# Second attention of a vision tower: split one-pass products for the first three key tiles of each batch

## The diff under test

For the key tiles 0, 1 and 2 (NS = 3) of every batch the `float32` product of probabilities and rows becomes three one-pass `float32r` products per half, high by high, high by low and low by high. The high part of the probabilities is a rounding copy on ScalarE behind the exponential, the low part a subtraction on POOL; VectorE makes the high part of the scaled rows and then the low part, where it made the scaled rows in one operation. POOL adds the experts' output of batch u+2 at the end of its turn u instead of that of batch u+1 at its start.

```diff
--- before.py
+++ after.py
@@ -1240,7 +1240,9 @@
     top_n = sb("top_n", [P, TPB])
     sum_s = sb("sum_s", [P, TPB])
     inv_s = sb("inv_s", [P, TPB])
-    NP = 3
+    NP, NS = 3, 3
+    p_hi, p_lo = ([sb(f"{n}{i}", [P, SEQ], F32R) for i in (0, 1)] for n in ("p_hi", "p_lo"))
+    xs_hi, xs_lo = ([sb(f"{n}{i}", [P, P], F32R) for i in (0, 1)] for n in ("xs_hi", "xs_lo"))
     prob = [sb(f"prob{i}", [P, SEQ]) for i in range(NP)]
     xs = [sb(f"xs{i}", [P, P]) for i in range(NP)]
     aT = sb("aT", [P, SEQ])
@@ -1268,7 +1270,7 @@
     o_st = [sem(f"p3_o_st{i}") for i in (0, 1)]
     names = ("gated h2 h20 st0 rs0 nm0 xn0 "
              "st rs nm xc xn x_ps x_hi x_lo k_ps k_hi k_lo "
-             "score top exp inv xs av aT o_ps h3 st_f rs_f nm_f xfc xf hT_ps hT_sb mean "
+             "score top exp p_hi p_lo inv xs_hi xs av aT o_ps h3 st_f rs_f nm_f xfc xf hT_ps hT_sb mean "
              "r_ps lg ex gate y_ps out").split()
     S = {n: sem("p3_did_" + n) for n in names}
     yt_t = m.yt_dram[0:TILES * P, :].rearrange("(b c p) d -> b p c d", b=B, p=P)
@@ -1350,13 +1352,25 @@
             need(pool, S["hT_ps"], 2 * u)
             normal(xf, h3[u % 2], rs_f, nm1_f, "xfc", "xf", 2 * u)
 
+        def low_probs(u, kt):
+
+            i = NS * u + kt
+            pool.wait_ge(S["p_hi"], i + 1)
+            if kt >= 2:
+                pool.wait_ge(S["av"], 8 * u + kt - 1)
+            pool.tensor_tensor(p_lo[kt % 2][:, :], prob[(8 * u + kt) % NP][:, :], p_hi[kt % 2][:, :].bitcast(F32),
+                               ALU.subtract).then_inc(S["p_lo"], 1)
+
+        add_experts(1)
         for u in range(B):
-            if u + 1 < B:
-                add_experts(u + 1)
+            for kt in range(NS):
+                low_probs(u, kt)
             if u + 1 < B:
                 normal_x(u + 1)
             if u > 0:
                 normal_f(u - 1)
+            if u + 2 < B:
+                add_experts(u + 2)
 
     def tensor(pe):
         def scores(u, kt):
@@ -1377,8 +1391,17 @@
 
             if kt == 0:
                 need(pe, S["aT"], 2 * u)
+            pe.wait_ge(S["xs"], 8 * u + kt + 1)
+            if kt < NS:
+                b = kt % 2
+                pe.wait_ge(S["p_lo"], NS * u + kt + 1)
+                for hf in halves:
+                    pe.matmul(half(ps_a, hf), xs_hi[b][:, :], half(p_hi[b], hf), start=(kt == 0), stop=False)
+                    pe.matmul(half(ps_a, hf), xs_hi[b][:, :], half(p_lo[b], hf), start=False, stop=False)
+                    mm = pe.matmul(half(ps_a, hf), xs_lo[b][:, :], half(p_hi[b], hf), start=False, stop=False)
+                mm.then_inc(S["av"], 1)
+                return
             pe.wait_ge(S["exp"], 8 * u + kt + 1)
-            pe.wait_ge(S["xs"], 8 * u + kt + 1)
             for hf in halves:
                 i = (8 * u + kt) % NP
                 mm = pe.matmul(half(ps_a, hf), xs[i][:, :], half(prob[i], hf),
@@ -1500,9 +1523,15 @@
 
         def exp(u, kt):
             need(act, S["av"], 8 * u + kt + 1 - NP)
+            if kt >= NP and kt - NP < NS:
+                act.wait_ge(S["p_lo"], NS * u + kt - NP + 1)
             act.wait_ge(S["top"], 8 * u + kt + 1)
             act.activation(prob[(8 * u + kt) % NP][:, :], ps_s[kt % 2][:, :], ACT.Exp, bias=top_n[:, kt:kt + 1],
                            accum_out=sum_s[:, kt:kt + 1]).then_inc(S["exp"], 1)
+            if kt < NS:
+                act.wait_ge(S["exp"], 8 * u + kt + 1)
+                need(act, S["av"], 8 * u + kt - 1 if kt >= 2 else 8 * (u - 1) + NS)
+                act.activation(p_hi[kt % 2][:, :], prob[(8 * u + kt) % NP][:, :], ACT.Copy).then_inc(S["p_hi"], 1)
 
         def high(dst, s_ps, s_hi, u):
             for hf in halves:
@@ -1580,6 +1609,14 @@
             dve.reciprocal(inv_s[:, kt:kt + 1], sum_s[:, kt:kt + 1]).then_inc(S["inv"], 1)
             dve.wait_ge(S["inv"], 8 * u + kt + 1)
             need(dve, S["av"], 8 * u + kt + 1 - NP)
+            if kt < NS:
+                b = kt % 2
+                dve.tensor_scalar(xs_hi[b][:, :], xn[u % 2][:, kt, :], inv_s[:, kt:kt + 1], None,
+                                  ALU.mult).then_inc(S["xs_hi"], 1)
+                dve.wait_ge(S["xs_hi"], NS * u + kt + 1)
+                dve.scalar_tensor_tensor(xs_lo[b][:, :], xn[u % 2][:, kt, :], inv_s[:, kt:kt + 1],
+                                         xs_hi[b][:, :].bitcast(F32), ALU.mult, ALU.subtract).then_inc(S["xs"], 1)
+                return
             dve.tensor_scalar(xs[(8 * u + kt) % NP][:, :], xn[u % 2][:, kt, :], inv_s[:, kt:kt + 1], None,
                               ALU.mult).then_inc(S["xs"], 1)

```

## The computation

```python
def _L1_attn_ref(x, Wq, bq, Wk, bk, Wv, bv):
    q = jnp.einsum('bnd,ed->bne', x, Wq) + bq
    k = jnp.einsum('bnd,ed->bne', x, Wk) + bk
    v = jnp.einsum('bnd,ed->bne', x, Wv) + bv
    scale = jnp.sqrt(jnp.float32(q.shape[-1])) + 1e-06
    scores = jnp.einsum('bqd,bkd->bqk', q, k) / scale
    attn = jax.nn.softmax(scores, axis=1)          # over the queries
    return jnp.einsum('bqk,bkd->bqd', attn, v)
...
h = h + _L1_attn_ref(_layernorm(h, axis=-1), ...)   # 8 x 1024 x 128
h = h + _L1_ffn_ref(_layernorm(h, axis=-1), ...)    # one expert per image, by the mean row
```

## Where the time went without the edit

| | before |
|---|---|
| time, median of 3 | 777.51 us |
| time of the profiled execution | 777.31 us |
| its span | 775.5 us |
| TensorE (PE) busy | 681.4 us (88%) |
| VectorE (DVE) busy | 521.5 us (67%) |
| ScalarE (ACT) busy | 383.3 us (49%) |
| GpSimd (POOL) busy | 312.7 us (40%) |
| probability product, L1384, 256 records | 120.9 us busy |
| row scaling, L1583, 64 records | 40.6 us busy, mean 634 ns |

### Its profile

One profiled execution on the slowest core, in us unless ns is written; L12 is line 12 of the kernel. 1 busy time (PEld: TensorE's weight loads), 2 busy tenths in 40 slices (PEclk: granted clock), 3 DMA queues, 4 the chain that ended last, 5 costly groups with the idle time before them and its releaser, 6 DMA issues.

```text
span 775.5 us, 15140 instructions
## 1 busy us (share of the span) xinstructions
PE 681.4 (88%) x5080; PEld 504.4 (65%) x5080; DVE 521.5 (67%) x1474; ACT 383.3 (49%) x788; POOL 312.7 (40%) x341
## 2 busy tenths in 40 slices
PE   2789989999999999529999997499999999999983
PEld 1556666666666666429999996266666666666652
DVE  3267777777777776554556554577797977978642
ACT  2445666666666665524434442453544535445332
POOL 2222554454554553334666665241442624414020
PEclk9999999999999999759999999699999999999996
DMA  8200000000000000043422221200022020000000
GB/s 222 92 5 5 18 19 18 18 18 19 20 23 16 19 19 19 14 106 102 147 78 79 77 80 61 83 28 1 0 55 55 0 55 2 26 28 2 27 28 27
DMA packets 51027, 33.15 MB, mean 43 GB/s; under 512 B 14468, under 2 KB 47480, under 8 KB 50712
## 3 DMA queue, kind: packets, MB, share of 16 engines
q1 hardware_dynamic: 45372, 22.35, 10.8%
q0 software_dynamic: 4416, 9.09, 3.3%
q10 hardware_dynamic: 1164, 0.76, 0.4%
HBM read 18.90 MB, written 14.72 MB: 43 GB/s over the span
## 4 chain that ended last, share of the span: by engine, by line
PE 74%; DVE 11%; POOL 5%; issue 4%; ACT 2%; DMA 2%; ACTq 0%; POOLq 0%; DVEq 0%; SPq 0%
PE p_ps_a L1384 14%; PE ps_y L1084 9%; PE p_ps_s L1371 4%; PE p_ps_r L478 4%; PE p_ps_s L1373 4%; PE p_ps_s L1372 4%; PE p_ps_s L467 3%; DVE p_prob L776 3%; PE ps_h L1074 2%; PE ps_h L1075 2%; PE p_ps_r L483 2%; PE ps_h L1076 2%; POOL p_xn L378 2%; PE p_ps_m L522 2%; PE p_ps_f L1449 2%
## 5 line engine op out<-in xcount | busy, mean ns | idle before, releaser
L1504 ACT ACTIVATE p_prob<-p_ps_s,p_top_n 128x1024 f32<-128x1024 f32 x64 | 71.4, 1116 | 123.8 <-DVE p_top_n L1575 123.8
L1384 PE MATMUL p_ps_a<-p_prob,p_xs 128*128 128x512 f32 x256 | 120.9, 595 | 0.4 <-DVE p_xs L1583 0.4
L1047 POOL DMA_INDIRECT yt_dram<-y_sb,to x74 | 72.3, 977 | 54.1 <-DVE y_sb L1177 38.2
L1575 DVE TENSOR_REDUCE p_top_n<-p_ps_s 128x1 f32<-128x1024 f32 x64 | 77.9, 1217 | 23.3 <-PE p_ps_s L1373 22.7
L776 DVE TENSOR_TENSOR p_prob<-p_ps_s,p_causal 128x1024 f32<-128x1024 f32 x64 | 77.9, 1218 | 13.2 <-PE p_ps_s L467 13.2
L352 POOL DMA_INDIRECT xs_dram<-p_send,p_row_i x64 | 62.9, 983 | 40.0 <-ACT p_send L744 18.8
L1084 PE MATMUL ps_y<-w,hid 128*128 x592 | 71.8, 275 | 0.0
L1371 PE MATMUL p_ps_s<-p_x_hi,p_k_hi 128*128 128x512 f32 x128 | 67.3, 526 | 2.7 <-DVE p_k_lo L1589 1.5
L1384 PEld LDWEIGHTS p_ps_a<-p_prob,p_xs 128*128 128x128 f32 x256 | 45.2, 190 | 36.7 <-issue 34.9
L1084 PEld LDWEIGHTS ps_y<-w,hid 128*128 128x128 f32 x592 | 69.0, 191 | 0.0
L1329 POOL TENSOR_TENSOR p_xn<-h,p_rs 128x512 f32<-128x512 f32 x14 | 14.3, 1041 | 119.3 <-DVE p_nm L1596 119.3
(11 more groups left out here) (235 smaller groups left out, 1637.3 us busy)
## 6 DMA issues: line engine op xcount, KB each, us to landing
xe<-xs_dram SPq DMA_DIRECT2D x37, 129.0 KB, 2.2
out<-p_o_sb SPq DMA_DIRECT2D x16, 256.0 KB, 2.3
back<-yt_dram SPq DMA_DIRECT2D x7, 512.0 KB, 4.3
w<-in_L_ffn_w SPq DMA_DIRECT2D x12, 256.0 KB, 5.3
yt_dram<-y_sb,to POOLq DMA_INDIRECT x74
xs_dram<-p_send,p_row_i POOLq DMA_INDIRECT x64, 2.4
we<-in_L_ffn_We SPq DMA_DIRECT2D x4, 256.0 KB
be<-in_L_ffn_be SPq DMA_DIRECT2D x1, 1024.0 KB
```

Of the source, the lines that this page charges most:

```text
L1047: pool.indirect_dma_start(out=m.yt_dram, in_=y_sb[(j - 1) % NY][:, s, :], in_offset=None, out_offset=bass.IndirectOffsetOnAxis(ap=to[(j - ...
L1384: mm = pe.matmul(half(ps_a, hf), xs[i][:, :], half(prob[i], hf), start=(kt == 0), stop=(kt == TPB - 1))
L1504: act.activation(prob[(8 * u + kt) % NP][:, :], ps_s[kt % 2][:, :], ACT.Exp, bias=top_n[:, kt:kt + 1], accum_out=sum_s[:, kt:kt + 1]).then ...
L1575: dve.tensor_reduce(top_n[:, kt:kt + 1], ps_s[kt % 2][:, :], AXX, ALU.max, negate=True).then_inc(S["top"], 1)
```

## On the chip

New time over old: 1.0399, so slower.

The changed kernel takes 807.8 us in the median (805.91 to 812.41), against 777.19 us before: ratio 1.0399, 95% interval 1.0358 to 1.0439, slower by 30.6 us. The profiled execution took 812.41 us with a span of 810.5 us, so its rows show some 5 us more than the median run.

The account below looks back on a forecast made before the run. A VectorE, ScalarE, POOL chain without slack was taken to bound each full batch from scores of tile 1 to the xf transposes. Six batches at +0.9 us (+5.4), batch 0 +2, last -1: +6.4, so 784 us, range 774 to 792.

Parts of the forecast that it names:

- TensorE's saving: Probability products of the split tiles: 0.34 us less per tile, 1.0 us per batch, turning into waiting.
- the added operations: Per split tile: a second VectorE operation, about 0.9 us per batch with waits, and POOL's subtraction, about 2.04 us.
- The wait of some tenths: Ahead of the probability product of key tile 2: it would wait some tenths behind ScalarE's copy and POOL's subtraction.
- VectorE beside POOL: Scaling of tile 2 while POOL subtracts, normalisation starting about 1 us later: by estimate 0 to 0.8 us more.
- The ends: Batch 0: +2 us, about 3 us of copy and subtraction less 1.0; last batch: -1, nothing next to prepare.

## Review

### Why the prediction was wrong

The forecast was slower, 784 us with a range to 792; measured were 807.8 us, 30.6 more than before. The direction and the place were right, the size was not.

**Right: TensorE's saving buys nothing.** The forecast held that a full batch of 32.0 us is bound by a chain over VectorE, ScalarE and POOL from the scores of tile 1 to the transposes of `xf`, so that the 1.0 us less on TensorE turn into waiting. With the passes and the copy alone (no subtraction on POOL, no second operation on VectorE) the kernel took 777.25 us against 776.62 before, and a batch still 32.0 us; TensorE's waits for VectorE had grown.

**Slightly short: the added operations.** VectorE makes the low part of the scaled rows in a second operation per tile. The forecast put about 0.3 us on each, 0.9 per batch, from the row of the scaling (0.29). It takes 0.35 us and with its wait costs 0.39, so 1.17 per batch. With two split tiles a full batch grew by two of these, to 32.8 us. POOL's subtraction was put at about 2.04 us, from two instructions of half its width; it takes 2.40, as a POOL addition of its own shape does in the kernel before. The wait of some tenths that the forecast saw ahead of the product of tile 2, for POOL's low part, is not there in a full batch: that part is ready at 692.47, and TensorE comes free at 692.67.

**The step that failed: VectorE beside POOL.** The forecast saw that the scaling of tile 2 takes 1.10 us instead of 0.29 while POOL runs, gave the effect "0 to 0.8 us more" per batch, and put 0 of it into the sum. It is 1.86 us in a full batch, for a reason that the row pointed to: a VectorE operation of this kind (a scaling in SBUF, or one with two SBUF inputs) stands still until POOL's running instruction ends. Of the 1.86, tile 2 has 0.67, within the 0 to 0.8; the other 1.19 fall on an operation that the forecast did not look at. It is `nm`, the shift of the next batch's normalisation, 8 columns wide. The third subtraction runs from 690.06 to 692.47, and `nm`, which took 0.16 us before, now takes 1.35: +1.19. POOL waits for exactly this `nm` to start the normalisation, so that starts 1.98 us later and not about 1. Its first instruction then holds the high rows of tile 2 (1.10 us, as in the kernel before) and its second the new low rows (1.03 us instead of 0.35, +0.67 along the chain). So 32.0 + 1.17 + 1.19 + 0.67 = 35.0 us, which is what a full batch takes at full clock.

The main cause of the measured 30.6 us is this: POOL's subtraction, beside which short VectorE operations on the path stand still. With it left out, the kernel took 787.9 us, 19.9 less; with it made but its result used by nobody, 810.4, so it is POOL's activity and not the wait for its result. With the same subtraction cut into eight instructions, which lengthens POOL's work, it took 798.5 us, with `nm` at 0.15 to 0.42 us. With the split for two tiles only it took 785.9 us: the first two cost 9.7 us together, and the third, whose subtraction meets `nm`, 22 us, its other costs included (the low rows of tile 2, and the clock below). The rest is VectorE's second operation: alone with the passes and the copy, without POOL's part, it makes 777.3 into 787.9. The two costs do not simply add: POOL's subtraction without VectorE's second operation gave 791.1 us, 13.8 more than 777.3, so the subtraction is worth 13.8 us alone and 19.9 on top of the other. In a full batch at full clock they make 1.6 and 1.8 us apart and 3.0 together. That the whole kernel loses more with both goes with the clock: of the profiled executions, only those with both, each subtraction in one instruction, lost it in one batch after another.

The Trainium skill, "SBUF — State Buffer", section "SBUF: two separate sides", says that VectorE and GpSimd share a port pair of the SBUF under an exclusive lock for the whole instruction, which GpSimd contends for with VectorE operations in a two-port mode or with two SBUF inputs. The rows agree: the two-input operations on SBUF (`nm`, low rows) end with POOL's instruction, and the maximum from PSUM (1.20 us) does not. The scaling, with one SBUF input, stands still too; no row shows its mode. By this rule the pieces should help and by a shared bandwidth they should not, and they did.

**Not reckoned: TensorE's clock.** Ahead of the probability product of tile 2 TensorE idles for 2.35 us. Behind that the granted clock falls in five of batches 1 to 6. Windows of the changed kernel (us, busy PE, PEld, DVE, ACT, POOL, TensorE's clock, DMA), before, during and after:

```profile
645.10:659.30 14.20, 10.84 (x54) 8.55 (x53) 13.19 (x37) 7.34 (x13) 9.95 (x6) 1.00 0.27 74
659.30:662.80 3.50, 3.50 (x10) 2.71 (x10) 3.00 (x17) 1.26 (x3) 1.33 (x2) 0.56 0.02 5
662.80:681.50 18.70, 18.68 (x81) 12.40 (x81) 13.90 (x27) 9.67 (x21) 8.30 (x6) 0.99 0.00 0
```

From 659.30 to 662.80 it is 0.56 in the mean, near the lower of its two levels (1.2 GHz), and then at 2.4 GHz again. Such full batches take 36.0 to 36.4 us instead of 35.0: another 1.0 to 1.4. Before the change the clock was 1.00 in batches 1 to 7, and so it was without the subtraction, without VectorE's low part, with two split tiles and with the subtraction in pieces, where TensorE's waits ahead of that product were at most 1.7 us. The Trainium skill, "TensorE: Matmul & The Clock Gate", section "What's actually happening", describes throttled as the default state from which activity frees the clock; the fall behind an idle stretch agrees. The kernel with the subtraction made but its result not used shows both kinds of batch with the same waits: full batches of 36.0 and 36.2 us with the fall, of 35.0, 35.2 and 35.0 without. So the fall costs about 1 us; why it comes in one batch and not in the next, with the same wait of 2.3 us, stays open.

**The ends.** For batch 0 the forecast was +2 us; it is +6.1. TensorE waits 2.0 us for the first subtraction, as foreseen, but a scaling also takes 2.28 us behind the second one, the product of tile 2 waits 2.0 us, and the clock is 0.95. Batch 1 was counted as a full one; it grew by 5.6 us, as the first subtraction holds its first scaling as well (1.71 us instead of 0.29, +1.4; without the subtraction the batch grew by 1.8 only). For batch 7 the forecast was -1, since nothing is prepared beside it; it is +3.9: two subtractions run back to back there and hold the two row operations of tile 1 for 1.74 and 2.33 us, and the clock is 0.90.

The sum by the rows: batches 1 to 6 +25.1 (six times 3.03, 1.4 more in batch 1, and 5.5 that go with the clock), batch 0 +6.1, batch 7 +3.9, the rest -0.1, together 35.0 us in the profiled execution; the median run is 30.6 above before. The profiled one is the longest of the runs, with the lowest mean clock (0.947 against 0.953 to 0.955).

### What to carry to other kernels

Where a short VectorE operation shows several times its usual duration, look at what POOL does at that moment and at which instant both end; work moved to POOL is not free for VectorE, and its price is the remainder of a POOL instruction for each such operation that lies on the path. Off the path it costs nothing: in the kernel before, a scaling took 1.93 us at 680.19 while TensorE stayed busy all the time. Before adding a POOL instruction of 2.4 us, list every scaling and every two-input VectorE operation on SBUF that falls into its span, small ones too, and ask which of them releases someone. And a busy TensorE is not yet the bound of a stretch: take its work away alone, and see whether the batch becomes shorter.

### What the runs showed of the hardware

- The standstill ignores the size of VectorE's operation: 8 columns waited 1.19 us. It follows the span of POOL's instruction: `nm` took 1.35 us behind one of 2.4 us and 0.15 to 0.42 behind pieces of 0.42 us.
- Not every VectorE operation stands still. In the changed kernel, beside POOL's instructions, the maximum from PSUM took 1.20 us, the sum of a PSUM and an SBUF operand 1.27 for two halves (687.51), a reciprocal on one column 0.15 (688.71) and the batch statistics 1.63, all as without POOL beside them.
- The same subtraction costs POOL 2.40 us in one instruction and 3.38 us in eight.
- An idle stretch of 2.35 us in a TensorE that is otherwise busy was followed by a stretch at the lower clock (0.56 from 659.30 to 662.80) in five of six batches of the changed kernel, and in three of six with the subtraction made but its result not used.
